# Operand places of VectorE's normalisation, router comparisons and the addition of q in a two-layer recurrent kernel

**Trace summary.** One profiled execution on the slowest core, in us unless ns is written; L12 is line 12 of the kernel. 1 busy time (PEld: TensorE's weight loads), 2 busy tenths in 40 slices (PEclk: granted clock), 3 DMA queues, 4 the chain that ended last, 5 costly groups with the idle time before them and its releaser, 6 DMA issues.

```text
span 383.5 us, 5741 instructions
## 1 busy us (share of the span) xinstructions
PE 325.3 (85%) x1658; PEld 257.6 (67%) x1658; DVE 292.9 (76%) x810; ACT 197.6 (52%) x347; POOL 236.4 (62%) x287
## 2 busy tenths in 40 slices
PE   1879659998799969998899969998799969995962
PEld 0547437877678847876688857877688858873641
DVE  2766957699678987699578977699678974896682
ACT  3786426942576426842586426942586327811402
POOL 6257423498448865598348865598448855693192
PEclk9999768999899999999699989999899989998996
DMA  7800000000000001000100000000000001000000
GB/s 230 251 1 0 2 2 0 3 0 2 27 1 2 1 0 30 1 2 0 28 2 1 2 1 27 2 1 3 27 1 2 1 0 29 0 0 3 0 27 27
DMA packets 7284, 7.06 MB, mean 18 GB/s; under 512 B 812, under 2 KB 5828, under 8 KB 7254
## 3 DMA queue, kind: packets, MB, share of 16 engines
q1 hardware_dynamic: 7254, 6.70, 5.9%
HBM read 4.60 MB, written 2.10 MB: 17 GB/s over the span
## 4 chain that ended last, share of the span: by engine, by line
PE 43%; POOL 24%; DVE 12%; issue 8%; ACT 2%; POOLq 1%; DVEq 0%; ACTq 0%
PE bank L295 39%; POOL sum L1494 8%; DVE xn L968 6%; POOL sum L1499 5%; POOL act_l L1486 4%; PE bank L305 4%; POOL sel L1504 2%; POOL rs L1439 2%; DVE prod L1198 1%; ACT act_h L679 1%; DVE st L955 1%; DVE qk L1129 1%; DVE qk_sum L1120 1%; POOL ohw L1465 0%; POOL ve L1435 0%
## 5 line engine op out<-in xcount | busy, mean ns | idle before, releaser
L1486 POOL TENSOR_TENSOR act_l<-act_c,act_h 128x512 fp32r<-128x512 f32 x64 | 83.8, 1320 | 51.8 <-ACT act_h L679 51.2
L1066 DVE TENSOR_TENSOR act_c<-act_s,bank 128x512 f32<-128x512 f32 x64 | 43.7, 683 | 26.7 <-ACT act_s L732 9.5
L732 ACT ACTIVATE act_s<-bank,vec 128x512 f32<-128x512 f32 x72 | 49.5, 687 | 24.9 <-PE bank L295 24.6
L1494 POOL TENSOR_TENSOR sum<-prod 128x512 f32<-128x512 f32 x32 | 43.3, 1353 | 16.8 <-DVE prod L1198 16.8
L679 ACT ACTIVATE act_h<-act_c 128x512 fp32r<-128x512 f32 x64 | 39.2, 623 | 18.3 <-PE bank L295 14.6
L968 DVE TENSOR_SCALAR xn<-xs,mv,rs 128x128 f32<-128x128 f32 x64 | 43.8, 743 | 5.0 <-POOL rs L1439 5.0
L295 PE MATMUL bank<-row_s,ones_s 128*128 128x512 f32 (+1 forms) x104 | 42.0, 404 | 5.8 <-ACT attT L679 4.8
L1198 DVE TENSOR_TENSOR prod<-bank,mask 128x512 f32<-128x512 f32 x64 | 42.6, 674 | 0.0
L295 PE MATMUL bank<-xh,wup_h 128*128 128x512 f32 x72 | 34.8, 483 | 0.0
L295 PE MATMUL bank<-act_h,wdn_h 128*128 128x512 f32 x72 | 30.0, 417 | 3.3 <-POOL act_l L1486 3.3
L295 PE MATMUL bank<-xl,wup_h 128*128 128x512 f32 x72 | 32.3, 449 | 0.0
(11 more groups left out here) (166 smaller groups left out, 810.5 us busy)
## 6 DMA issues: line engine op xcount, KB each, us to landing
out<-xs SPq DMA_DIRECT2D x8, 256.0 KB, 2.3
wup<-w_up SPq DMA_DIRECT2D x1, 576.0 KB, 3.9
wdn<-w_dn SPq DMA_DIRECT2D x1, 576.0 KB
wex<-w_ex SPq DMA_DIRECT2D x1, 512.0 KB
cst<-consts SPq DMA_DIRECT2D x1, 281.5 KB, 3.0
xs<-x SPq DMA_DIRECT2D x1, 256.0 KB, 2.6
wqkv<-w_qkv SPq DMA_DIRECT2D x1, 192.0 KB
wpj<-w_pj SPq DMA_DIRECT2D x1, 64.0 KB, 3.6
```

The source lines that it names most:

```text
L732: nc.scalar.activation(act_s[k][:, :], UP[k % 2][:, :], ACT.Silu, bias=vec[:, V_UP + e:V_UP + e + 1]).then_inc(s_silu, 1)
L1066: v.tensor_tensor(act_c[k % NC][:, :], act_s[k][:, :], CB[:, :], ALU.mult).then_inc(s_scaled, 1)
L1486: g.tensor_tensor(act_l[k % NR][:, :], src[:, :], act_h[k % NR][:, :].bitcast(F32), ALU.subtract).then_inc(s_act_l, 1)
L1494: g.tensor_tensor(sum4[b][:, :, :], prod[b][:, 0], prod[b][:, 1], ALU.add).then_inc(s_sum4, 1)
```

**Old kernel.**

| what | value |
|---|---|
| time, median of 3 runs | 383.67 us (383.48 to 387.76) |
| the profiled execution's own time | 385.32 us |
| its span | 383.5 us |
| mean granted TensorE clock | 0.939 |
| TensorE matmul busy | 325.3 us (85%) |
| VectorE busy | 292.9 us (76%) |
| GpSimd busy | 236.4 us (62%) |
| ScalarE busy | 197.6 us (52%) |
| chain that ended last | TensorE 43%, GpSimd 24%, VectorE 12%, issue 8% |

**Task.**

```python
xn = _layernorm(x)
s = _L0_attn_ref(xn, ...)                  # causal linear attention, one head of 8, tiled to 128 channels
g = _silu(_L0_ffn_ref(xn, ...))            # top 2 of 8 experts, and a shared one
x = x + s * g
xn = _layernorm(x)
s = _L1_attn_ref(xn, ...)
g = _silu(_L1_ffn_ref(xn, ...))
x = x + s * g

def _layernorm(x, eps=1e-05):
    return (x - mean(x)) / sqrt(var(x) + eps)

def _L1_attn_ref(x, ...):                  # 16 heads of 8
    q, k, v = ...
    q, k = softmax(q), softmax(k)          # over the 8 channels of a head
    D_inv = 1.0 / (q * k.sum(tokens)).sum(-1)
    context = einsum('bhnd,bhnv->bhdv', k, v)
    out = (q @ context) * D_inv + q
    return out @ Wp.T + bp

def _L1_ffn_ref(x, ...):
    h = relu(x @ W1 + b1)
    logits = h @ W2 + b2
    sel = argmax(softmax(logits))
    return sum over e of (x @ expert_W[e] + expert_b[e]) * (sel == e)
```

**Patch.**

- Normalisation: `rs` (128x4) is copied into a free corner of a PSUM bank, and the four operations become scalar_tensor_tensor with that copy, broadcast along the row, as the second tensor, in place of tensor_scalar with two scalars from SBUF.
- Router of layer 0: the indices found by max_index are compared as they are (uint32), with no conversion to float ahead.
- Router of layer 1: the conversion goes too, and the numbers 0 to 7 to compare with come from PSUM, as eight more columns of the logits' matmul; the mask is made right after the indices, and the second `l_qkv` waits for the mask.
- Indicator of heads beside the context: tensor_tensor in place of tensor_scalar.
- Addition of q: the operation from SBUF to SBUF goes. VectorE now makes `attT` from the transpose in PSUM by adding `qT`, which is there already; ScalarE's copy of `attT` goes. In VectorE's order this stands after the eighth `l_prod` and ahead of `l_norm`.

Declarations of tiles and semaphores, and the order in the last batches, are left out below; the order changes there in the same way.

```diff
...
@@ -132,6 +130,7 @@
         CB, Y = ps[2], ps[3]
         A0, A1 = ps[4:6]
         L0, L1 = ps[6:8]
+        rs0_ps, rs1_ps = A0[:, 0:NT], L0[:, 3 * C:3 * C + NT]
 
         ident = cst[:, C_ID:C_ID + P]
         tri = cst[:, C_TRI:C_TRI + P]
...
@@ -411,7 +409,7 @@
             def l_xT(c):
                 pe.wait_ge(s_xn1, c + 1)
                 if positive(c):
-                    pe.wait_ge(s_att, c)
+                    pe.wait_ge(s_att_m, c)
                 transpose_tiles(lambda t: L0[:, t * P:(t + 1) * P], lambda t: xn1[:, t, :], P, P).then_inc(s_xT1, 1)
 
             def l_hid(c):
@@ -427,7 +425,7 @@
                 if t == 0:
                     pe.wait_ge(s_xl1, c + 1)
                 if t == 1:
-                    pe.wait_ge(s_topib, c + 1)
+                    pe.wait_ge(s_mask, c + 1)
                 if t >= 2:
                     pe.wait_ge(s_qk_sub, c * NT + t - 1)
                 s = slice(t * P, (t + 1) * P)
@@ -440,7 +438,7 @@
             def l_logits(c):
                 pe.wait_ge(s_hT, c + 1)
                 for t in range(NT):
-                    last = mm(L1[:, t * E:(t + 1) * E], hT[:, t * P:(t + 1) * P], wr2[:, :])
+                    last = mm(L1[:, t * 2 * E:(t + 1) * 2 * E], hT[:, t * P:(t + 1) * P], wr2[:, :])
                 last.then_inc(s_lg, 1)
 
             def l_ctx(c):
@@ -463,7 +461,7 @@
                 last.then_inc(s_nd, 1)
 
             def l_attT(c):
-                pe.wait_ge(s_att, c + 1)
+                pe.wait_ge(s_att_m, c + 1)
                 transpose_tiles(lambda t: L1[:, t * P:(t + 1) * P], lambda t: att[:, t, :], P, P).then_inc(s_attT_ps, 1)
 
             def l_expert(c, n):
@@ -775,13 +773,8 @@
                 act.wait_ge(s_qT_ps, c + 1)
                 if positive(c):
                     act.wait_ge(s_nd, c)
+                    act.wait_ge(s_attT, c)
                 identity(qT[:, :], L1[:, :]).then_inc(s_qT, 1)
-
-            def l_attT(c):
-                act.wait_ge(s_attT_ps, c + 1)
-                if positive(c):
-                    act.wait_ge(s_s1, c)
-                identity(attT[:, :], L1[:, :]).then_inc(s_attT, 1)
 
             def l_gate(c):
                 act.wait_ge(s_sel1, c * NT + NT)
...
@@ -960,12 +950,16 @@
                     last = v.bn_aggr(mv[:, t, :], st[:, t, :])
                 return last
 
-            def normalise(c, s_rstd, s_xT, s_xn, xn, src, mv, rs):
+            def normalise(c, s_rstd, s_rs_ps, s_xT, s_xn, xn, src, mv, rs, rs_ps):
                 dve.wait_ge(s_rstd, c + 1)
+                v.tensor_copy(rs_ps, rs[:, :]).then_inc(s_rs_ps, 1)
+                dve.wait_ge(s_rs_ps, c + 1)
                 if positive(c):
                     dve.wait_ge(s_xT, c)
                 for t in range(NT):
-                    last = v.tensor_scalar(xn[:, t, :], src(t), mv[:, t, 0:1], rs[:, t:t + 1], ALU.subtract, ALU.mult)
+                    last = v.scalar_tensor_tensor(xn[:, t, :], src(t), mv[:, t, 0:1], rs_ps[:, t:t + 1].broadcast_to([P, C]),
+                                                  ALU.subtract, ALU.mult)
                 last.then_inc(s_xn, 1)
 
             def x_of(c):
@@ -988,7 +982,9 @@
                 aggregate(mv0, st0).then_inc(s_stats0, 1)
 
             def a_norm(c):
-                normalise(c, s_rstd0, s_xT0, s_xn0, xn0, x_of(c), mv0, rs0)
+                if positive(c):
+                    dve.wait_ge(s_combT, c)
+                normalise(c, s_rstd0, s_rs0_ps, s_xT0, s_xn0, xn0, x_of(c), mv0, rs0, rs0_ps)
 
             def a_xl(c):
                 dve.wait_ge(s_xh0, c + 1)
@@ -1019,7 +1015,7 @@
             def a_topi(c):
                 dve.wait_ge(s_top8, c + 1)
                 if positive(c):
-                    dve.wait_ge(s_topf, c)
+                    dve.wait_ge(s_onehot, c)
                 passed()
                 for t in range(NT):
                     last = v.max_index(topi[:, t, :], top8[:, t, :], kvg[:, t, G_COL:G_COL + E])
@@ -1027,13 +1023,11 @@
 
             def a_onehot(c):
                 dve.wait_ge(s_topi, c + 1)
-                v.tensor_copy(topf[:, :, :], topi[:, :, 0:2]).then_inc(s_topf, 1)
-                dve.wait_ge(s_topf, c + 1)
                 if positive(c):
                     dve.wait_ge(s_ohw, c)
-                v.tensor_tensor(onehot[:, :, :, :].rearrange("p t k e -> p (t k) e"),
-                                cst[:, C_IOTA:C_IOTA + E].rearrange("p (o e) -> p o e", o=1).broadcast_to([P, NT * 2, E]),
-                                topf[:, :, :].rearrange("p t (k o) -> p (t k) o", o=1).broadcast_to([P, NT * 2, E]),
+                v.tensor_tensor(onehot[:, :, :, :],
+                                cst[:, C_IOTA:C_IOTA + E].rearrange("p (u o e) -> p u o e", u=1, o=1).broadcast_to([P, NT, 2, E]),
+                                topi[:, :, 0:2].rearrange("p t (k o) -> p t k o", o=1).broadcast_to([P, NT, 2, E]),
                                 ALU.is_equal).then_inc(s_onehot, 1)
 
             def a_tot(c):
@@ -1091,7 +1085,9 @@
                 aggregate(mv1, st1).then_inc(s_stats1, 1)
 
             def l_norm(c):
-                normalise(c, s_rstd1, s_xT1, s_xn1, xn1, x_of(c), mv1, rs1)
+                if positive(c):
+                    dve.wait_ge(s_att_m, c)
+                normalise(c, s_rstd1, s_rs1_ps, s_xT1, s_xn1, xn1, x_of(c), mv1, rs1, rs1_ps)
 
             def l_xl(c):
                 dve.wait_ge(s_xh1, c + 1)
@@ -1104,7 +1100,7 @@
                     if positive(c):
                         dve.wait_ge(s_qT_ps, c)
                     if positive(c):
-                        dve.wait_ge(s_att, c)
+                        dve.wait_ge(s_att_m, c)
                 v.tensor_reduce(qk_max[:, t, :], z, AX_X, ALU.max).then_inc(s_qk_max, 1)
 
             def l_subtract(c, t):
@@ -1134,7 +1130,7 @@
                 if positive(c):
                     dve.wait_ge(s_nd, c)
                 v.tensor_tensor(ctxn[:, 0:C], L0[:, 0:C], cst[:, C_BLK:C_BLK + C], ALU.mult)
-                v.tensor_scalar(ctxn[:, C:C + NH], cst[:, C_IND:C_IND + NH], L0[:, C:C + 1], None, ALU.mult).then_inc(s_ctx_sb, 1)
+                v.tensor_tensor(ctxn[:, C:C + NH], L0[:, C:C + 1].broadcast_to([P, NH]), cst[:, C_IND:C_IND + NH], ALU.mult).then_inc(s_ctx_sb, 1)
 
             def l_dinv(c):
                 dve.wait_ge(s_nd, c + 1)
@@ -1156,32 +1152,33 @@
                                                dinv[:, t, :].rearrange("p (h o) -> p h o", o=1).broadcast_to([P, NH, HS]), ALU.mult)
                 last.then_inc(s_att_m, 1)
 
-            def l_addq(c):
-                dve.wait_ge(s_att_m, c + 1)
-                v.tensor_tensor(att[:, :, :], att[:, :, :], qk[:, :, 0:C], ALU.add).then_inc(s_att, 1)
+            def l_attT(c):
+                dve.wait_ge(s_attT_ps, c + 1)
+                dve.wait_ge(s_qT, c + 1)
+                if positive(c):
+                    dve.wait_ge(s_s1, c)
+                v.tensor_tensor(attT[:, :], L1[:, :], qT[:, :], ALU.add).then_inc(s_attT, 1)
 
             def l_top8(c):
                 dve.wait_ge(s_lg, c + 1)
                 passed()
                 for t in range(NT):
-                    last = v.max(top8b[:, t, :], L1[:, t * E:(t + 1) * E])
+                    last = v.max(top8b[:, t, :], L1[:, t * 2 * E:t * 2 * E + E])
                 last.then_inc(s_top8b, 1)
 
             def l_topi(c):
                 dve.wait_ge(s_top8b, c + 1)
                 passed()
                 for t in range(NT):
-                    last = v.max_index(topib[:, t, :], top8b[:, t, :], L1[:, t * E:(t + 1) * E])
+                    last = v.max_index(topib[:, t, :], top8b[:, t, :], L1[:, t * 2 * E:t * 2 * E + E])
                 last.then_inc(s_topib, 1)
 
             def l_mask(c):
                 dve.wait_ge(s_topib, c + 1)
                 if positive(c):
                     dve.wait_ge(s_mask, c)
-                v.tensor_copy(topfb[:, :], topib[:, :, 0]).then_inc(s_topfb, 1)
-                dve.wait_ge(s_topfb, c + 1)
-                v.tensor_tensor(mask[:, :, :], cst[:, C_IOTA:C_IOTA + E].rearrange("p (o e) -> p o e", o=1).broadcast_to([P, NT, E]),
-                                topfb[:, :].rearrange("p (t o) -> p t o", o=1).broadcast_to([P, NT, E]), ALU.is_equal).then_inc(s_mask, 1)
+                v.tensor_tensor(mask[:, :, :], L1[:, 0:NT * 2 * E].rearrange("p (t u e) -> p t u e", t=NT, u=2)[:, :, 1, :],
+                                topib[:, :, 0:1].broadcast_to([P, NT, E]), ALU.is_equal).then_inc(s_mask, 1)
 
             def l_prod(c, n):
                 t, half = n // 2, n % 2
@@ -1301,10 +1298,10 @@
                 l_max(i - 1, 0)
                 m_scale(i, 3)
                 l_topi(i - 1)
+                l_mask(i - 1)
                 l_subtract(i - 1, 0)
                 l_max(i - 1, 1)
                 m_scale(i, 4)
-                l_mask(i - 1)
                 a_xl(i + 1)
                 l_subtract(i - 1, 1)
                 l_max(i - 1, 2)
```

(29 more changed lines are left out.)

**Predicted.** TensorE was taken to bound most of the span, idling mostly for the changed operations. 13 + 6 + 2 + 2 = 23 us at best, taken as 19 us, gave 364.5 us, between 356 and 374.

**After the run.** The kernel now needs 8.0% less time.

The changed kernel takes 354.59 us in the median of 4 runs (353.62 to 355.68), the kernel before 383.66 us; the ratio is 0.920, with a 95% interval of 0.916 to 0.924. That is 29.1 us less.

What follows compares the result with a forecast made beforehand.

Steps and rivals of the forecast that it cites:

- Layer 1's normalisation, 1.6 us eight times, 13 us: Ahead of the transposes of layer 1's xn: each shorter normalisation gives its whole 1.6 us, eight times, 13 us.
- Layer 0's normalisation, no more than the wait behind it, 0.9 us seven times, 6 us: Layer 0's normalisations: each gives at most TensorE's wait behind it, about 0.9 us, seven times, 6 us.
- The clock, 2 us: Matmuls behind the shorter gap: fewer slow ones; 2 us an iteration possible, a tenth to a fifth counted, 2 us over the kernel.
- The addition of q, 2 us: Transpose of att starts earlier; up to 7.3 us of TensorE's wait could return, 2 us counted because of VectorE's new addition.
- the routers' conversions: Routers of both layers: dropping the conversions was taken as mostly off the path, 0 us.
- A deduction of 4 us, since GpSimd's chain would keep part: GpSimd's own chain, which ends in rs, keeps part of the 23 us gain, so 19 us were taken.
- The way to the other side: Normalisations stay as long; copy (0.28 us) and addition of q (0.68 us) add 8 us: 391.5 us; chance of slower 0.03.

**Why the prediction had the direction right and the size wrong.**

**The main cause: normalising operations that no longer wait for GpSimd.** The new normalisation alone, with rs in PSUM, took the kernel from 384.56 to 363.52 us, 21 of the 29 us; all the rest of the change alone gave 8.2 (both figures hold some of the clock's gain, which either part brings). VectorE's operations from SBUF to SBUF took turns with GpSimd's. The timeline of the kernel before shows it at the end of an iteration (start, us, operation), here the first of the four operations:

```profile
224.20 1.27 POOL L1494 TENSOR_TENSOR sum<-prod 128x512 f32<-128x512 f32 x1
224.26 1.29 DVE L968 TENSOR_SCALAR xn<-xs,mv,rs 128x128 f32<-128x128 f32 x1 [0.35 <-POOL rs L1439]
```

and the second:

```profile
225.47 0.88 DVE L968 TENSOR_SCALAR xn<-xs,mv,rs 128x128 f32<-128x128 f32 x1
225.55 0.72 POOL L1499 TENSOR_TENSOR sum<-sum 128x256 f32<-128x256 f32 x1
```

Each ends 0.08 us after the operation of GpSimd beside it: GpSimd's first from 224.20 to 225.47, VectorE's to 225.55; GpSimd's next to 226.27, VectorE's to 226.35. The four took 2.9 us. It is so in the whole kernel before: the 35 of the 64 operations that took over 0.4 us all ended 0.08 to 0.09 us after an operation of GpSimd, and the 23 that ran while GpSimd stood idle took 331 to 347 ns. In the changed kernel 60 of the 64 run beside GpSimd, and none takes over 349 ns. The same four take 1.12 us there, beside the same additions of GpSimd (the row shows the first three):

```profile
130.31 1.27 POOL L1491 TENSOR_TENSOR sum<-prod 128x512 f32<-128x512 f32 x1
130.44 0.17 DVE L956 COPY bank<-rs 128x4 f32<-128x4 f32 x1 [0.37 <-POOL rs L1436]
130.64 0.86 DVE L961 SCALAR_TENSOR_TENSOR xn<-xs,mv,bank 128x128 f32<-128x128 f32 x3
```

With rs read from SBUF by the same new operation the median was 610 ns again, and the kernel took 380.83 us. The Trainium skill, "SBUF — State Buffer", section "Who interferes with whom", says that VectorE and GpSimd share a pair of ports under an exclusive lock: an instruction of VectorE with two inputs in SBUF contends with one of GpSimd that reads SBUF, and with one of VectorE in a two-port mode whoever issues first blocks the other for the whole instruction. The traces agree, at 343 against 610 ns in the median; which of the two cases the old form fell under, no run here shows. By the prediction this was the cause too, read from the 743 ns of the mean beside 281 ns for an operation with an operand in PSUM.

**Where the time went, iteration by iteration.** A middle iteration runs from one transpose of layer 1's xn to the next, with the transpose of layer 0's xn between. Means over five middle iterations, worked out from the start times of these transposes in each timeline:

| us | layer 1's to layer 0's | layer 0's to layer 1's | iteration |
|---|---|---|---|
| before | 10.67 | 32.24 | 42.91 |
| before, gaps filled with matmuls | 9.67 | 32.26 | 41.93 |
| normalisation alone | 8.75 | 30.78 | 39.53 |
| all but the normalisation | 9.72 | 31.64 | 41.36 |
| changed | 8.80 | 30.06 | 38.86 |

Read down the columns, 3.93 of the 4.05 us of an iteration are told apart: layer 1's normalisation 1.46 (32.24 to 30.78); the addition of q and the order around it 0.60 (32.24 to 31.64); TensorE's clock 1.00 (10.67 to 9.67); layer 0's normalisation 0.87 (9.67 to 8.80). The clock's gain belongs to no part alone. With all but the normalisation the gap of TensorE stayed at 1.79 us, and yet the clock held in most iterations, so that the first column reads 9.72 there, too; with the normalisation alone it held in all.

**The terms of the prediction, one by one.**

- *Layer 1's normalisation, 1.6 us eight times, 13 us*: right. From the end of rs to the transposes it was 2.97 us before and 1.48 after; an iteration won 1.46 us, an estimated 11.7 us in eight.
- *Layer 0's normalisation, no more than the wait behind it, 0.9 us seven times, 6 us*: right, 0.87 us, an estimated 6.1 us in seven.
- *The clock, 2 us*: mis-sized, the largest miss, and the step that failed most. The prediction saw 2.0 us an iteration in the matmuls of 0.63 us behind the gap, and then cut them to a tenth or a fifth without a row that said so. Filling the gaps of the kernel before with matmuls shows 1.0 us an iteration, some 7 us (an estimate) over six middle iterations and the last batch. In the changed kernel the price was measured directly: with VectorE held up so that a gap of 1.77 us came back, it took 371.05 us; with the same hold-up and 78 matmuls more in the gaps, 362.52. Those 8.5 us are the clock's: the two traces differ in the middle iterations only in the stretch behind the gap. The last batch pays as well: behind its last transposes of xn the clock read 0.66 before and 1.00 after the change.
- *The addition of q, 2 us*: too small. All but the normalisation brings 0.60 us an iteration beside the clock, an estimated 4.8 us in eight. The prediction looked at TensorE's wait, where VectorE's new addition stands in the way again (7.1 us in seven waits). The gain came by another way: the addition stood ahead of the aggregation of the statistics from which GpSimd makes rs. GpSimd in the kernel before:

```profile
221.98 0.78 POOL L1504 TENSOR_TENSOR sel<-sum 128x128 f32<-128x128 f32 x1
222.94 0.19 POOL L1435 TENSOR_SCALAR ve<-mv 128x4 f32<-128x4 f32 x1 [0.17 <-DVE mv L960]
223.21 1.02 POOL L1439 TENSOR_TENSOR rs<-ve,mhalf 128x4 f32<-128x4 f32 x1
```

and after the change:

```profile
128.50 0.46 POOL L1501 TENSOR_TENSOR sel<-sum 128x128 f32<-128x128 f32 x1
129.04 0.20 POOL L1432 TENSOR_SCALAR ve<-mv 128x4 f32<-128x4 f32 x1
129.32 1.02 POOL L1436 TENSOR_TENSOR rs<-ve,mhalf 128x4 f32<-128x4 f32 x1
```

  Without the addition GpSimd's wait for the statistics falls from 0.17 to less than 0.1 us, and its own operation just ahead, which had run beside the addition from SBUF to SBUF, is 0.32 us shorter. The two bring rs earlier by 0.4 us, and xn, which waits for it, with it. The other 0.2 us was won further ahead in GpSimd's chain; whether by the routers' conversions, which the prediction put at nothing, or by another of the small edits, was not run.
- *A deduction of 4 us, since GpSimd's chain would keep part*: wrong. VectorE still waits for that chain (its copy of rs waits 7.6 us in all), but the chain ended earlier, and nothing was kept back.

Together, as an estimate that carries the means of five iterations over to all: 11.7 + 6.1 + 7 + 4.8 = 29.6 us, against 29.1 measured. The first and the last batch were not taken apart in this way, so the closeness of the two is in part luck.

**The way to the other side** (the operations stay as long, 391.5 us) did not come: no operation took over 349 ns.

**What to carry to other kernels.**

A mean far above the shortest of the same form (743 ns beside 331) was a wait here, and on VectorE beside a busy GpSimd it was removed by placing one small operand in PSUM, for a copy of 165 ns. Two parts of a change may each remove the same slow clock, so look at the traces before their gains are added up. When TensorE waits in such a place, price the gap twice, by its length and by the slower matmuls counted behind it in the trace; do not shrink the second without a row. An operation that is hidden behind the engine it feeds may still hold up another engine's input in its own queue: look at what stands behind it, too.

**What the runs showed of the hardware.**

- Adding matmuls made a kernel faster: 78 of 384 columns into idle gaps took 371.05 to 362.52 us. The Trainium skill, "TensorE: Matmul & The Clock Gate", section "What's actually happening", says that the clock is gated by how busy the engine has been; the granted clock of 0.50 to 0.72 behind four of six empty gaps and 1.00 behind all the filled ones agrees. These are means over 5 us of stretches at 1.2 and at 2.4 GHz.
- The same gap did not always have the same outcome. With 1.77 us of idle time ahead of the transposes each time, the granted clock behind them was 0.50 to 0.72 in four iterations and 1.00 in two. In the changed kernel with the old normalisation, a gap of 1.79 us left it at 1.00 in five iterations of six. What decides between them is left open.
- Where GpSimd is idle the place of the operand brings nothing: the normalising operations that ran while GpSimd was idle took 331 to 347 ns from SBUF before, and with rs in PSUM all took 339 to 349 ns.
